# Moving value projections, gate-weight splitting and a softmax exponential in an eight-core transformer kernel

**Profiler page.** One profiled execution on the slowest core, in us unless ns is written; L12 is line 12 of the kernel. 1 busy time (PEld: TensorE's weight loads), 2 busy tenths in 40 slices (PEclk: granted clock), 3 DMA queues, 4 the chain that ended last, 5 costly groups with the idle time before them and its releaser, 6 DMA issues.

```text
span 163.3 us, 4654 instructions; the slowest of 8 cores (161.5 to 163.3 us)
## 1 busy us (share of the span) xinstructions
PE 150.1 (92%) x1453; PEld 119.2 (73%) x1453; DVE 103.2 (63%) x316; ACT 92.6 (57%) x334; POOL 45.1 (28%) x61
## 2 busy tenths in 40 slices
PE   5969999999999998999999899983899899999992
PEld 2349799999798996888996435951554668999992
DVE  1655897946474459577214683479457887877762
ACT  3045288528567186876662139994657974275420
POOL 1303257325286065226301103708002002100000
PEclk9999999999999999999999999999699999999999
DMA  5899992000000000000005970000000000000000
GB/s 91 181 331 332 321 335 96 4 0 0 4 2 4 2 2 4 0 0 4 4 0 149 227 187 8 4 0 4 0 0 2 2 4 0 0 2 4 0 32 32
DMA packets 3814, 9.69 MB, mean 59 GB/s; under 512 B 720, under 2 KB 1360, under 8 KB 3536
## 3 DMA queue, kind: packets, MB, share of 16 engines
q1 hardware_dynamic: 3792, 9.41, 19.9%
HBM read 9.15 MB, written 0.26 MB: 58 GB/s over the span
## 4 chain that ended last, share of the span: by engine, by line
PE 72%; ACT 10%; issue 6%; DVE 5%; DMA 5%; SPq 1%; POOL 0%; DVEq 0%; ACTq 0%; POOLq 0%
PE bank L400 8%; PE bank L1345 8%; PE bank L334 7%; PE bank L345 7%; ACT at_exp L1123 6%; PE bank L1414 5%; PE bank L428 5%; DMA wqk<-in_wqk 5%; PE bank L443 5%; PE bank L414 4%; PE bank L806 2%; DVE norm_z L175 2%; PE bank L1201 2%; PE bank L1462 2%; PE bank L1215 1%
## 5 line engine op out<-in xcount | busy, mean ns | idle before, releaser
L486 ACT ACTIVATE pc_exp<-bank,pc_neg_max 128x128 f32<-128x128 f32 x64 | 22.7, 375 | 7.1 <-DVE pc_neg_max L601 7.1
L645 POOL TENSOR_TENSOR pc_probs<-pc_exp,pc_exp_rsum 128x512 f32<-128x512 f32 x16 | 16.7, 1042 | 26.7 <-DVE pc_exp_rsum L608 20.7
L1123 ACT ACTIVATE at_exp<-bank,at_neg_max 128x64 f32<-128x64 f32 x64 | 16.9, 340 | 3.3 <-DVE at_neg_max L1135 3.3
L400 PE MATMUL bank<-pc_kvT,pc_q 128*128 128x128 f32 x128 | 16.5, 276 | 0.4 <-issue 0.4
L400 PEld LDWEIGHTS bank<-pc_kvT,pc_q 128*128 128x128 f32 x128 | 15.5, 191 | 1.1 <-issue 0.8
L497 ACT ACTIVATE pc_probsT<-bank 128x512 f32<-128x512 f32 x16 | 9.6, 606 | 10.6 <-PE bank L414 10.6
L486 ACT ACTIVATION_READ_ACCUMULATOR pc_exp<-bank,pc_neg_max 128x1 f32 x64 | 13.7, 214 | 0.0
L521 DVE COPY pc_v<-bank 128x512 f32<-128x512 f32 x16 | 10.9, 682 | 4.2 <-PE bank L345 3.9
L1355 ACT ACTIVATE mg_silu<-bank 128x256 f32<-128x256 f32 x18 | 6.7, 384 | 11.5 <-PE bank L1345 8.7
L601 DVE TENSOR_REDUCE pc_neg_max<-bank 128x4 f32<-128x512 f32 x16 | 11.0, 685 | 3.5 <-PE bank L400 3.4
L806 PE MATMUL bank<-zero 128*128 128x512 bf16 x46 | 12.6, 388 | 0.0
(11 more groups left out here) (185 smaller groups left out, 384.0 us busy)
## 6 DMA issues: line engine op xcount, KB each, us to landing
w<-in_w SPq DMA_DIRECT2D x2, 1024.0 KB, 11.8
wqk<-in_wqk SPq DMA_DIRECT2D x4, 384.0 KB, 8.2
wg<-in_wg SPq DMA_DIRECT2D x1, 576.0 KB, 6.5
wu<-in_wu SPq DMA_DIRECT2D x1, 576.0 KB, 10.2
wd<-in_wd SPq DMA_DIRECT2D x1, 576.0 KB, 9.7
kv<-in_kv SPq DMA_DIRECT2D x2, 256.0 KB, 6.5
wv<-in_wv SPq DMA_DIRECT2D x1, 512.0 KB, 10.4
wout<-in_wout SPq DMA_DIRECT2D x1, 512.0 KB, 10.7
```

The source lines that it names most:

```text
L400: mm = pe.matmul(bank[c % 2][:, k * P:(k + 1) * P], self.q[:, b, h:h + 2, :], self.kvT[:, b, :], start=True, stop=True)
L486: e = act.activation(self.ex[i][:, k, :], bank[i][:, k * P:(k + 1) * P], ACT.Exp, bias=self.nmax[i][:, k:k + 1], scale=-1.0, accum_out=sel ...
L645: pool.tensor_tensor(self.pn[n % 2][:], self.ex[n % 2][:], self.rz[n % 2][:].unsqueeze(2).to_broadcast((P, 4, P)), ALU.mult).then_inc(self ...
L1123: e = act.activation(self.ex[i][:, j, :], bank[i][:, j * S:(j + 1) * S], ACT.Exp, bias=self.nmax[i][:, j:j + 1], scale=-1.0, accum_out=Non ...
```

**Old kernel.**

| what | value |
|---|---|
| median of 3 runs | 165.59 us (165.19 to 166.82) |
| profiled execution, time / span of its slowest core | 164.79 us / 163.3 us |
| TensorE busy | 150.1 us (92%) |
| VectorE / ScalarE / GpSimd busy | 103.2 / 92.6 / 45.1 us |
| TensorE busy in 40 to 60 us / 110 to 120 us | 20.00 of 20 us / 6.96 of 10 us |
| granted clock in 110 to 120 us (other stretches from 40 us on: 1.00) | 0.83 |
| a VectorE minimum over 128x512 (L1135) | 0.69 us |

**Computes.**

```python
x = x + perceiver_attn(ctx, layernorm(x))        # 16 heads of 64; keys and values from [ctx, x]
x = x + expert_choice_ffn(layernorm(x))          # 8 experts, top 16 rows of each batch
# masked attention: 16 heads of 8
q, k, v = z @ wq + bq, ctx @ wk + bk, ctx @ wv + bv       # z = layernorm(x)
attn = softmax(q @ k.T / sqrt(8) + (1 - mask) * -1e9) * fside
x = x + (attn @ v) @ wo + bo
# mixture: 16 experts of 64, top 2, and a shared one of 128
x = x + shared(z) + sum_e c_e * (silu(z @ Wg_e) * (z @ Wu_e)) @ Wd_e   # z = layernorm(x)
```

**Change tried.** The value matmuls (`kv:1`, `kv:2`) move in TensorE's list from inside the first attention to the expert-choice block of half 1, and write banks 0 and 1 instead of bank 6. Their additions on VectorE move with them. The masked scores wait for them. ScalarE no longer rounds the gate and up weights and the selection matrix: GpSimd does, in six pieces of 384 columns (each one copy and one subtraction) and two of 512 columns of the selection matrix. The normalisation's last operation is a `scalar_tensor_tensor`. The last batch of each half in the masked attention subtracts the row minimum on VectorE and takes one exp over 512 columns. All four lists are in another order.

```diff
     def apply(self, dve):
         for k in range(HT):
-            dve.tensor_scalar(self.z[:, k, :], self.x(k), self.mv[:, k, 0:1], self.rstd[:, k:k + 1], ALU.subtract,
-                              ALU.mult).then_inc(self.s_z.sem, 1)
+            dve.scalar_tensor_tensor(self.z[:, k, :], self.x(k), self.mv[:, k, 0:1],
+                                     self.rstd[:, k:k + 1].to_broadcast((P, D)), ALU.subtract, ALU.mult
+                                     ).then_inc(self.s_z.sem, 1)
...
+    def value_bank(self, half):
+        return self.G.bank[half]
...
-            if half == 0:
-                pe.wait_ge(self.s_kc, 1)
-            else:
-                pe.wait_ge(self.s_vc, 2)
+            G.wait(pe, "ctxT")
+            G.wait(pe, "aw")
+            pe.wait_ge(self.pc.s_e, NC0 - 1 + half)
...
+        b = self.batch(k, 2)
+        if b == HB - 1:
+            dve.wait_ge(*self.s_mn.at(b + 1))
+            dve.wait_ge(*self.s_t.at(b - 1))
+            dve.wait_ge(*self.s_sum.at(b // 2))
+            dve.tensor_tensor(self.ex[b % 2][:], self.banks[b % 2][:].rearrange("p (j s) -> p j s", j=2 * NJ),
+                              self.nmax[b % 2][:].unsqueeze(2).to_broadcast((P, 2 * NJ, S)), ALU.subtract
+                              ).then_inc(self.s_sub.sem, 1)
...
+            if b == HB - 1:
+                if half == 0:
+                    act.wait_ge(*self.s_sub.at(1))
+                    act.activation(self.ex[i][:], self.ex[i][:], ACT.Exp, scale=-1.0).then_inc(self.s_e.sem, 1)
+                return
...
+    PIECE = 3
+    STEPS = 2 * BLOCKS // PIECE
...
+    def split(self, k):
+        return ("wg", "wu")[k % 2], slice(k // 2 * self.PIECE * P, (k // 2 + 1) * self.PIECE * P)
...
+    def gpsimd(self, pool, k):
+        if k < self.STEPS:
+            name, cols = self.split(k)
+            self.G.wait(pool, name)
+            pool.tensor_copy(self.high[name][:, cols], self.G[name][:, cols]).then_inc(self.s_hi, 1)
+            pool.wait_ge(self.s_hi, k + 1)
+            pool.tensor_tensor(self.low[name][:, cols], self.G[name][:, cols], self.high[name][:, cols].bitcast(F32),
+                               ALU.subtract).then_inc(self.s_lo, 1)
         else:
+            cols = slice((k - self.STEPS) * 4 * P, (k - self.STEPS + 1) * 4 * P)
+            pool.wait_ge(self.G.loaded["sel"][0], 16 * P // (2 * E1))
+            pool.tensor_copy(self.sel[:, cols], self.G["sel"][:, cols]).then_inc(self.s_sel, 1)
...
 ORDER, "tensor":
-        ec0:12 pc:106 pc:114 ec0:14 pc:121 pc:109 ec0:16 pc:129 ec0:15 pc:137 ec0:17:18 idle0:4 ec0:20 ec1:2
-        idle0:2 ec1:4 idle0:8 as0:0 ec1:8 as0:2 idle0:5 as0:4 ec1:10 idle1:4 ec1:12 as0:9 idle6:1 as0:14
+        pc:98 pc:85 pc:105 pc:92 ec0:8 pc:100:101 pc:107 pc:99 pc:115 ec0:10 pc:114 pc:106 ec0:12 pc:121 pc:109
+        pc:129 ec0:14:15 pc:137 ec0:16:18 idle0:4 ec0:20 ec1:2 kv:1 ec1:4 kv:2 idle2:2 as0:0 ec1:8 as0:2 idle7:5
+        as0:4 idle7:1 ec1:10 idle7:3 ec1:12 as0:9 idle6:1 as0:14
...
 ORDER, "vector":
-        ec0:13 pc:112 pc:106 pc:109 ec0:17 pc:137 ec1:0:1 ec0:21 ec1:5 ec0:22 ec1:7 ec1:9 as0:5 ec1:11
+        pc:109 pc:137 ec0:17 ec1:0:1 ec0:21 kv:1 ec1:5 ec0:22 ec1:7 kv:2 ec1:9 as0:5 ec1:11 as0:10 as0:8 ec1:13
...
 ORDER, "gpsimd":
-        mx1:0 st:0:1 mx0:0 st:5 st:2 st:6 kv:0 pc:7 pc:14 pc:21 pc:28 pc:35 pc:42 pc:49 kv:2:4 pc:56 kv:5 kv:1
-        kv:6 pc:63 pc:70 kv:7 pc:77 ec0:0 pc:84 kv:8 pc:91 pc:98 pc:105 kv:9 pc:112 ec0:12 ec1:0 ec0:21 ec1:12
-        mw:0 as0:0 as0:8 as0:13 ec1:21 as0:18 mw:1 as0:23 ao0:16 as1:8 as1:13 as1:18 as1:23 as1:0 ao1:16
+        st:0:1 st:5 st:2 pc:7 mx1:0 pc:14 pc:21 st:6 pc:28 pc:35 pc:42 pc:49 pc:56 pc:63 kv:2:3 pc:70 pc:77
+        ec0:0 pc:84 kv:0 pc:91 pc:98 pc:105 kv:1 pc:112 kv:4 ec0:12 kv:5:7 mx0:0 ec1:0 ec0:21 kv:8 mw:0 kv:9
+        as0:0 mw:1 as0:8 ec1:12 as0:13 ec1:21 mw:2 as0:18 as0:23 as1:0 mw:3 ao0:16 as1:8 mw:4 mw:6 as1:13 as1:18
+        mw:5 mw:7 as1:23 ao1:16
```

More of the change, by code:

```diff
@@ L739, in tensor @@
             half = k - 1
-            if half == 0:
-                pe.wait_ge(self.s_kc, 1)
-            else:
-                pe.wait_ge(self.s_vc, 2)
+            G.wait(pe, "ctxT")
+            G.wait(pe, "aw")
+            pe.wait_ge(self.pc.s_e, NC0 - 1 + half)
             for b in range(HB):
                 for jp in range(2):
-                    mm = pe.matmul(bank[jp * S:(jp + 1) * S, b * D:(b + 1) * D], G["ctxT"][:, HB * half + b, :],
+                    mm = pe.matmul(self.value_bank(half)[jp * S:(jp + 1) * S, b * D:(b + 1) * D], G["ctxT"][:, HB * half + b, :],
                                    G["aw"][:, 2, :], start=True, stop=True)
@@ L769, in vector @@
                 dve.tensor_tensor(self.by_pair(self.vb[rows, batches], jp),
-                                  self.by_pair(bank[rows].rearrange("p (b c) -> p b c", b=HB), jp),
+                                  self.by_pair(self.value_bank(half)[rows].rearrange("p (b c) -> p b c", b=HB), jp),
                                   self.by_pair(G["rows"][rows, 0:1, :].to_broadcast((S, HB, D)), jp), ALU.add
@@ L858, in tensor @@
         if k == 2:
-            pe.wait_ge(self.kv.s_vc, self.kv.COPIED)
+            pe.wait_ge(self.kv.s_kc, 1)
             pe.wait_ge(*self.norm2.s_z.at(HT))
@@ L1063, in __init__ @@
         self.s_s, self.s_mn = sem("s_s", HB), sem("s_mn", HB)
+        self.s_sub = sem("s_sub")
         self.s_e = sem("s_e", HB)
@@ L1090, in tensor @@
                 pe.wait_ge(kv.s_kx, 2 * NJ)
+                pe.wait_ge(kv.s_vc, kv.COPIED)
                 pe.wait_ge(kv.s_prep, kv.PREPARED)
@@ L1117, in scalar @@
             if half == 0:
-                act.wait_ge(*self.s_mn.at(b + 1))
-                if b >= 2:
+                if b < HB - 1:
+                    act.wait_ge(*self.s_mn.at(b + 1))
+                if 2 <= b < HB - 1:
                     act.wait_ge(*self.s_t.at(b - 1))
                     act.wait_ge(*self.s_rz.at(b - 1))
+            if b == HB - 1:
[3 more added lines that the diff above has]
+                return
             for j in range(half * NJ, half * NJ + NJ):
@@ L1288, in vector @@
         pass
+    def split(self, k):
+        return ("wg", "wu")[k % 2], slice(k // 2 * self.PIECE * P, (k // 2 + 1) * self.PIECE * P)
     def scalar(self, act, k):
[L1291 to L1294, removed]
-        else:
[L1296 to L1304, removed]
+        pass
+    def gpsimd(self, pool, k):
[6 more added lines that the diff above has]
+                               ALU.subtract).then_inc(self.s_lo, 1)
+        else:
+            cols = slice((k - self.STEPS) * 4 * P, (k - self.STEPS + 1) * 4 * P)
+            pool.wait_ge(self.G.loaded["sel"][0], 16 * P // (2 * E1))
+            pool.tensor_copy(self.sel[:, cols], self.G["sel"][:, cols]).then_inc(self.s_sel, 1)
 class GateUp:
@@ L1334, in tensor @@
             bank, mw = self.G.bank[self.banks[m % len(self.banks)]], self.mw
+            if m % mw.PIECE == 0:
+                pe.wait_ge(mw.s_lo, 2 * (m // mw.PIECE + 1))
             if m == 0:
-                pe.wait_ge(mw.s_lo, 2)
                 pe.wait_ge(*self.s_zl.at(1))
@@ L1457, in spread @@
             pe.wait_ge(*self.s_ctc.at(1))
+        if m == 5:
+            pe.wait_ge(self.mw.s_sel, 2)
         if m == 2 and self.before:
```

**Outcome.** The kernel now needs 1.7% less time.

The changed kernel takes 163.03 us (median of 5 runs) against 165.59 us before; the ratio is 0.9834, with a 95% interval of 0.9801 to 0.9867. That is a gain of 1.7%, 2.6 us between the medians, where 4.8 us had been forecast. One run of 180.04 us of the changed kernel was disturbed and is not in the ratio.

A forecast was written before the change was run, and what follows sets the result against it. The prediction took TensorE to bound the kernel for its first 90 us. Its terms, 2.4 + 2.2 + 0.5 + 1.1 - 1.4 = 4.8 us off 165.6, gave 160.8 us, between 158.6 and 163.4 us.

The forecast's parts named there:

- the hold: Second normalisation of half 1, near 111 us: pair takes 3.05 us beside GpSimd's subtraction; removing most gives 2.2 us.
- another form of the instruction: Normalisation near 111 us: another form of VectorE's tensor_scalar, with pieces a third as long, counted together at 2.2 us.
- the pair near 62 us: The same normalisation pair near 62 us takes 1.51 us instead of the usual 0.60; counted at 0.5 us.
- 2.0 us of values: First attention, before 60 us: value matmuls take the place of filler matmuls later, about 2.0 us less.
- ScalarE's relief: ScalarE leads the chain from 97 to 107 us; its 1.21 us conversion goes to GpSimd, counted at 0.7 us.
- The costs of 1.4 us: Charges against the gain: 0.8 us for VectorE's value additions and 0.6 us for reciprocals waiting behind GpSimd's pieces.
- VectorE's value additions: Four additions now in front of the second gating and the first row minimum; charged 0.8 us.
- The reciprocals: On GpSimd, reciprocals wait behind a piece of its conversions; charged 0.6 us.
- the single exp of the last batches: Eight last-batch exps of 1.75 us become one of about 0.6 us behind a 0.69 us VectorE subtraction; 0.4 us.

**Why the prediction was right in direction and too large.**

**The main cause.** The kernel before lost its time in one place. At 111.32 us VectorE began the normalisation of half 1, at 111.42 GpSimd began a 2.62 us subtraction over 1152 columns, and the normalisation's pair of VectorE instructions, 0.60 us elsewhere, took 3.05 us. TensorE stood still 2.44 us, and on six of the eight cores its granted clock fell in that stretch (0.66 to 0.83 over 110 to 120 us). The change cuts the subtraction into pieces of 384 columns that lie elsewhere in GpSimd's list, and the pair takes 0.77 us. That this is the cause was shown from the kernel before: with that one subtraction cut in thirds and run later, and the products that read it waiting for each third, it took 162.02 us, 0.9772 of its time (0.9701 to 0.9842). With the cutting and the move of all conversions to GpSimd alone it took 162.31 us, 0.9823 (0.9795 to 0.9851). The whole change took 0.9834 (0.9801 to 0.9867).

**How the lead is counted below.** The first scores start at different times on different cores. So leads over the kernel before are counted from each core's own first scores, as the mean of the eight cores of the profiled execution. By this count the changed kernel is 3.3 us ahead at the end of the span.

**What the hold was counted at was right.** The prediction took 2.2 us for it. The lead grew from 1.4 us at the expert output product of half 1 to 3.7 us at the transposes behind the normalisation.

**The fall of the clock was left out, and it helped.** In the kernel before, two cores kept a granted clock of 1.00 over 110 to 120 us. They went from those transposes to the first exp of half 1 in 5.19 us, the other six in 6.19 to 6.96. After the change all eight needed 5.18 to 5.27. From the first scores to the end of the span the two cores took 144.9 us and the six 146.0 to 146.6, so the fall cost those six 1.0 to 1.7 us. The prediction had no term for this gain. That its total still came out within the stated range is in part luck.

**That another form of the instruction helps: wrong beside the subtraction.** The prediction counted on another form (`scalar_tensor_tensor` in the change) as well as on the pieces. In the kernel before, that form alone was held for 2.97 us, and the kernel took 165.01 us, 0.9981 of its time (0.9959 to 1.0004). With the old form put back, the changed kernel took 162.33 us. The instruction that was chosen reads two tensors from SBUF, and so does the plain product that was stretched from 0.18 to 0.57 us. The Trainium skill says why in SBUF — State Buffer, "Who interferes with whom": VectorE and GpSimd share a pair of ports as an exclusive lock, which a VectorE instruction with two SBUF inputs needs against a GpSimd instruction that reads SBUF, and a `tensor_scalar` in its two-port mode needs against any. The traces agree: both forms ended within 0.4 us of the subtraction beside them. Beside a GpSimd memset the form did matter, as the last section shows.

**That the pair near 62 us gives 0.5 us: too much.** It takes 1.31 us instead of 1.50, and TensorE's wait for it falls from 0.49 to 0.23 us. What holds it there is GpSimd's softmax product over 512 columns (1.05 us), which the change leaves whole.

**That TensorE bounds the first attention, so that its 2.0 us of values come off: wrong, and the largest miss.** It was busy 20.00 of 20 us from 40 to 60 us, and the chain of waits ran through it. With the values alone moved, TensorE was busy 18.75 us there, waited 0.8 and 0.4 us for ScalarE's copies, and reached the last output products 0.6 us earlier, of which 0.2 us were left at the expert output product of half 1. The kernel took 0.9964 of its time (0.9931 to 0.9996). A gapless engine had a second chain close beside it. The changed kernel, whose lists are in another order as well, leads by 2.4 us at the expert output product of half 0. That is near what was forecast up to there, but the values explain only a part of it, so the agreement is luck. Of this lead 1.0 us is gone at the same product of half 1.

**That ScalarE's relief gives 0.7 us: wrong.** The kernel before with the one subtraction cut and moved (162.02 us) keeps all three conversions on ScalarE. With the conversions on GpSimd and nothing else changed, the expert output product of half 1 came 0.3 us later, not earlier. The trace of before shows why the first conversion cost so little, and the last line is the same exp after the change:

```profile
100.21 0.69 DVE L1135 TENSOR_REDUCE at_neg_max<-bank 128x8 f32<-128x512 f32 x1 [2.12 <-PE bank L1099]
...
101.18 0.98 ACT L1123 ACTIVATE at_exp<-bank,at_neg_max 128x64 f32<-128x64 f32 x4
```

```profile
100.57 0.93 ACT L1134 ACTIVATE at_exp<-bank,at_neg_max 128x64 f32<-128x64 f32 x4 [0.71 <-DVE at_neg_max L1146]
```

ScalarE had to wait for this row minimum in any case, which VectorE ran from 100.21 to 100.90 us. The conversion ran from 100.13 to 101.34, so it delayed the exp behind it, at 101.18, by some 0.2 us. After the change that exp waits 0.71 us for VectorE.

**The costs of 1.4 us: too small, and one of them in another place.** Between the two expert output products 1.0 us of the lead went. VectorE's value additions (four of 0.43 us) stand there in front of the gating: with the values alone moved, 0.4 us went in this stretch, and with the conversions alone moved to GpSimd 0.3 us. The reciprocals were not what waited behind GpSimd's pieces. The last normalisation of half 0 was, 1.38 us instead of 0.60, with TensorE waiting 1.27 us. From the first exp of half 1 to the transposes behind this normalisation 1.4 us of the lead went. With the piece moved behind the next reciprocals, the changed kernel took 161.19 us, 0.9711 of the kernel before (0.9649 to 0.9774), and 0.8 us of that lead stayed.

**Not settled.** What the single exp of the last batches gives (0.4 us in the prediction) was not tried by itself, nor was the new order of the first attention, which by the leads above does more there than the values alone. Nor was the subtraction cut without being moved, or moved without being cut. The rest of the lead lost between the first exp of half 1 and the mixture's transposes (0.6 us) was not traced.

**What to carry to other kernels.**

When a short VectorE operation takes several times its usual time, look at what GpSimd runs beside it and whether both end together. The cure here was to cut and move GpSimd's work. The one other VectorE form that was tried was held beside a subtraction just as the old one, and helped only beside a memset. And TensorE busy without a gap does not price what is taken out of it: ask whether the next matmul's operand is ready earlier.

**What was not expected of the hardware.**

GpSimd's memset held the old form of the normalisation (`tensor_scalar`) and not the new one (`scalar_tensor_tensor`). In the changed kernel with the old form put back, a product and then a memset run on GpSimd beside the first normalisation:

```profile
60.24 1.05 POOL L645 TENSOR_TENSOR pc_probs<-pc_exp,pc_exp_rsum 128x512 f32<-128x512 f32 x1
60.38 1.94 DVE L175 TENSOR_SCALAR norm_z<-resid,norm_meanvar,norm_rstd 128x128 f32<-128x128 f32 x2 [0.97 <-POOL norm_rstd L170]
61.22 0.96 POOL L779 MEMSET kv_values<- 128x1024 f32 x1
```

In the changed kernel the same stands beside the new form:

```profile
61.99 1.05 POOL L646 TENSOR_TENSOR pc_probs<-pc_exp,pc_exp_rsum 128x512 f32<-128x512 f32 x1
62.13 1.31 DVE L175 SCALAR_TENSOR_TENSOR norm_z<-resid,norm_meanvar,norm_rstd 128x128 f32<-128x128 f32 x2 [0.97 <-POOL norm_rstd L170]
62.97 0.96 POOL L780 MEMSET kv_values<- 128x1024 f32 x1
```

The `tensor_scalar` pair lasts 1.94 us, past the end of the memset (60.38 + 1.94 = 62.32; 61.22 + 0.96 = 62.18), the `scalar_tensor_tensor` pair 1.31 us, to 0.4 us behind the product and through half of the memset. So the form does matter beside a GpSimd instruction that only writes: 0.6 us here. TensorE waited 0.85 us for the old form and 0.23 for the new. The medians did not show it (162.33 us with the old form, 163.03 with the new, in different batches). But counted from the first scores to the end of the span, in the mean of eight cores, the old form took 143.00 us and the new one 142.56: 0.4 us of the 0.6 reached the end.
